# The maximum over partitions for the context scales: GpSimd all-reduce, or VectorE block transpose and a DRAM scratch

**Trace summary.** How to read it: one execution, slowest core, us unless ns; L and a number is a source line. 1 busy time by engine, 2 the same in 40 slices (tenths; PEclk the granted TensorE clock), 3 DMA queues, 4 the chain that set the end, 5 groups by cost and what they waited for, 6 DMA issues and landing times.

```text
span 7031.1 us, 101076 instructions
## 1 busy us (share of the span) xinstructions
PE 6519.9 (93%) x30883; PEld 5419.1 (77%) x30885; DVE 2122.5 (30%) x3479; ACT 1952.2 (28%) x3474; POOL 1879.5 (27%) x1907
## 2 busy tenths in 40 slices
PE   0666799988989999999999999999999999999998
PEld 0555678777778888888888888888888888888887
DVE  2777863511112221223222222132222323233121
ACT  2344432112112222223222223232232323233221
POOL 1433322255542222222222222222222222222221
PEclk9877899999999999999999999999999999999999
DMA  1122242223223343434333334343444435344232
GB/s 57 71 73 72 78 138 60 51 52 86 48 58 95 83 96 72 96 96 131 96 96 94 94 96 116 75 120 87 114 109 105 131 81 158 96 131 131 60 60 54
DMA packets 235017, 635.56 MB, mean 90 GB/s; under 512 B 45454, under 2 KB 45456, under 8 KB 234960
## 3 DMA queue, kind: packets, MB, share of 16 engines
q0 software_dynamic: 135888, 387.30, 25.7%
q1 hardware_dynamic: 99072, 247.62, 10.3%
HBM read 424.46 MB, written 210.34 MB: 90 GB/s over the span
## 4 chain that ended last, share of the span: by engine, by line
PE 78%; issue 8%; POOL 5%; DVE 4%; DMA 3%; ACT 1%; POOLq 0%; DVEq 0%; ACTq 0%
PE bank L1025 24%; PE bank L1027 24%; PE bank L1026 24%; PE bank L1020 4%; POOL slots L464 3%; DMA out_dram<-row_out,idx_s 3%; PE bank L1130 2%; ACT w_hi L499 1%; DVE w_raw L661 1%; DVE w_lo L679 1%; POOL w_raw L365 0%; POOL scr L394 0%; PE bank L1049 0%; DVE w_raw L747 0%; DVE amax L742 0%
## 5 line engine op out<-in xcount | busy, mean ns | idle before, releaser
L1025 PE MATMUL bank<-w_hi,xT_hi 128*128 128x512 f32 x5856 | 2343.2, 400 | 152.4 <-DVE xT_lo L765 143.1
L1027 PE MATMUL bank<-w_hi,xT_lo 128*128 128x512 f32 x5856 | 2302.4, 393 | 0.0
L1026 PE MATMUL bank<-w_lo,xT_hi 128*128 128x512 f32 x5856 | 2299.1, 393 | 0.0
L1025 PEld LDWEIGHTS bank<-w_hi,xT_hi 128*128 128x128 f32 x5856 | 1113.8, 190 | 381.5 <-DVE xT_lo L765 98.0
L1027 PEld LDWEIGHTS bank<-w_hi,xT_lo 128*128 128x128 f32 x5856 | 1111.7, 190 | 239.6
L1026 PEld LDWEIGHTS bank<-w_lo,xT_hi 128*128 128x128 f32 x5856 | 1115.3, 190 | 220.8
L422 POOL DMA_INDIRECT out_dram<-row_out,idx_s x334 | 543.5, 1627 | 2276.4 <-ACT row_out L585 2190.6
L1025 PE MATMUL bank<-w_hi,hT_hi 128*128 128x512 f32 x2672 | 1077.0, 403 | 5.9 <-issue 5.9
L1026 PE MATMUL bank<-w_lo,hT_hi 128*128 128x512 f32 x2672 | 1047.7, 392 | 0.0
L1027 PE MATMUL bank<-w_hi,hT_lo 128*128 128x512 f32 x2672 | 1047.5, 392 | 0.0
L804 DVE TENSOR_TENSOR hid<-bank,silu 128x512 f32<-128x512 f32 x334 | 230.5, 690 | 2559.8 <-PE bank L1027 2559.7
(11 more groups left out here) (174 smaller groups left out, 3999.6 us busy)
## 6 DMA issues: line engine op xcount, KB each, us to landing
w_raw<-in_L_ffn_w_gate_dram SPq DMA_DIRECT2D x32, 2048.0 KB, 9.6
w_raw<-in_L_ffn_w_up_dram SPq DMA_DIRECT2D x32, 2048.0 KB, 12.0
w_raw<-in_L_ffn_w_down_dram SPq DMA_DIRECT2D x32, 2048.0 KB, 7.9
tokens<-scr POOLq DMA_DIRECT2D x33, 512.0 KB, 4.2
w_raw<-in_ctx_dram SPq DMA_DIRECT2D x32, 512.0 KB, 4.4
w_raw<-in_x_dram SPq DMA_DIRECT2D x32, 512.0 KB, 3.5
out_dram<-row_out POOLq DMA_DIRECT2D x32, 512.0 KB, 2.9
idx_g<-slots POOLq DMA_DIRECT2D x337, 1.0 KB, 3.5
```

What stands on the lines that cost most here:

```text
L1025: pe.matmul(dst, xs[0], ws[0], start=first, stop=False)
L1026: pe.matmul(dst, xs[0], ws[1], start=False, stop=False)
L1027: return pe.matmul(dst, xs[1], ws[0], start=False, stop=last)
```

**Starting point.**

| what | before |
|---|---|
| time of the profiled execution | 7032.61 us |
| its span | 7031.1 us |
| TensorE, VectorE, ScalarE, GpSimd busy, share of the span | 93%, 30%, 28%, 27% |
| the same in the stretch 300 to 500 us (200 us) | 136.51, 145.84, 87.61, 74.45 us |
| granted TensorE clock, 300 to 500 us | 0.76 |
| granted TensorE clock, 950 to 7031 us | 0.99 |
| last context tile's maximum over partitions | at 770.7 us |
| one batch of 8 steps (ScalarE line L499 on the chain at 375.62, and again at 598.33 us) | 222.7 us |

**Computes.**

```python
def quant_act(x):        # one scale for each row and block of 128 columns
    xb = x.reshape(E, M, K // 128, 128)
    safe = jnp.maximum(jnp.max(jnp.abs(xb), axis=-1, keepdims=True), 1e-4)
    return ((xb * (448.0 / safe)).astype(float8_e4m3fn).astype(float32) * (safe / 448.0)).reshape(E, M, K)

def quant_weight(w):     # one scale for each block of 128 rows by 128 columns
    wb = w.reshape(E, N // 128, 128, K // 128, 128)
    safe = jnp.maximum(jnp.max(jnp.abs(wb), axis=(2, 4), keepdims=True), 1e-6)
    return ((wb * (448.0 / safe)).astype(float8_e4m3fn).astype(float32) * (safe / 448.0)).reshape(E, N, K)

x = x + jnp.einsum('emk,enk->emn', quant_act(layernorm(x)), quant_weight(ctx))
x = x + moe(layernorm(x))    # top 8 of 32 experts and a shared expert
```

**Modification.** GpSimd's all-reduce over partitions is gone. VectorE pads its 128x8 maxima to 128x32 with zeros, transposes them in blocks of 32x32, and reduces each row: partition 32r+k then holds the maximum of column block k over the 32 partitions of group r. The sync queue stores these 128 values to DRAM and loads all of them back into every partition, and VectorE reduces over the 4 groups.

```diff
+    ctx_max = nc.dram_tensor("ctx_max", [2, P], F32, kind="Internal").ap()
-        amax_c = sb("amax_c", [P, KB])
-        amax_all = [sb(f"amax_all{n}", [P, KB]) for n in range(2)]
+        amax_c = sb("amax_c", [P, 32])
+        amax_t = sb("amax_t", [P, 32])
+        amax_q = [sb(f"amax_q{n}", [P, 1]) for n in range(2)]
+        amax_b = [sb(f"amax_b{n}", [P, P]) for n in range(2)]
+        amax_all = sb("amax_all", [P, KB])
@@ loads(t), the sync queue; between the load of ctx and the load of x
+                m = c.lag(2)
+                if m.real():
+                    sp.wait_ge(s_amax_q, m.count(1, 1))
+                    sp.sem_inc(s_passed)
+                    with nc.allow_non_contiguous_dma(reason="one value per partition"):
+                        sp.dma_start(ctx_max[m.n:m.n + 1, :].rearrange("o p -> p o"), amax_q[m.n][:]).then_inc(s_amax_st[m.n], 16)
+                    after(sp, s_cinv, m.count(1, -1))
+                    sp.sem_inc(s_passed)
+                    sp.wait_ge(s_amax_st[m.n], m.half(16, 16))
+                    sp.sem_inc(s_passed)
+                    sp.dma_start(amax_b[m.n][:], ctx_max[m.n].partition_broadcast(P)).then_inc(s_amax_b[m.n], 16)
@@ pool_step(t)
-                if c.real():
-                    pool.wait_ge(s_amax, c.count(1, 1))
-                    after(pool, s_cinv, c.count(1, -1))
-                    pool.sem_inc(s_passed)
-                    pool.partition_all_reduce(amax_all[c.n][:], amax_c[:], P, RMAX).then_inc(s_amax_all, 1)
@@ context_scales(c), VectorE
-                    v.wait_ge(s_amax_all, c.count(1, 1))
-                    link(v.tensor_scalar(cinv[:, 0, :], amax_all[c.n][:], W_EPS, None, ALU.max))
+                    v.wait_ge(s_amax_b[c.n], c.half(16, 16))
+                    link(v.tensor_reduce(amax_all[:], amax_b[c.n].rearrange("p (r k) -> p k r", k=32)[:, 0:KB, :], AX_X, ALU.max))
+                    link(v.tensor_scalar(cinv[:, 0, :], amax_all[:], W_EPS, None, ALU.max))
@@ dve_step(t)
-                    after(v, s_amax_all, c.count(1))
-                    v.tensor_reduce(amax_c[:], v3(ring(cin, c), KB, P), AX_X, ALU.max, apply_absolute_value=True).then_inc(s_amax, 1)
+                    start(s_dve_cm, c.count(K_CM))
+                    link(v.tensor_reduce(amax_c[:, 0:KB], v3(ring(cin, c), KB, P), AX_X, ALU.max, apply_absolute_value=True))
+                    link(v.transpose(amax_t[:], amax_c[:]))
+                    after(v, s_amax_st[c.n], c.half(16))
+                    v.tensor_reduce(amax_q[c.n][:], amax_t[:], AX_X, ALU.max).then_inc(s_amax_q, 1)
@@ ahead of phase A, VectorE
+            v.memset(amax_c[:], 0.0).then_inc(s_zero, 1)
+            v.wait_ge(s_zero, 1)
```

More of the change, by code:

```diff
@@ L13 @@
 AX_X = mybir.AxisListType.X
-RMAX = bass.bass_isa.ReduceOp.max
 P = 128
@@ L122, in xattn_moe_program @@
         s_sqrt = [sem("s_sqrt0"), sem("s_sqrt1")]
-        s_amax = sem("s_amax")
-        s_amax_all = sem("s_amax_all")
+        s_zero = sem("s_zero")
+        s_amax_t = sem("s_amax_t")
+        s_amax_q = sem("s_amax_q")
+        s_amax_st = [sem("s_amax_st0"), sem("s_amax_st1")]
+        s_amax_b = [sem("s_amax_b0"), sem("s_amax_b1")]
         s_cinv = sem("s_cinv")
@@ L155, in xattn_moe_program @@
         s_dve_ctx = sem("s_dve_ctx")
+        s_dve_cm = sem("s_dve_cm")
         s_dve_cs = sem("s_dve_cs")
@@ L663, in rounding_step @@
                 return v.tensor_scalar(dst, dst, 2.0 ** -6, 1.5 * 2.0 ** 20, ALU.max, ALU.mult)
-            K_CS, K_C, K_Q, K_P, K_R = 1, 2, 13, 2, 4
+            K_CM, K_CS, K_C, K_Q, K_P, K_R = 2, 1, 3, 13, 2, 4
             def split_lo(c, parts, before):
@@ L704, in dve_step @@
                     v.wait_ge(s_cin[c.n], c.half(16, 16))
-                    after(v, s_amax_all, c.count(1))
-                    v.tensor_reduce(amax_c[:], v3(ring(cin, c), KB, P), AX_X, ALU.max, apply_absolute_value=True).then_inc(s_amax, 1)
+                    start(s_dve_cm, c.count(K_CM))
[3 more added lines that the diff above has]
+                    v.tensor_reduce(amax_q[c.n][:], amax_t[:], AX_X, ALU.max).then_inc(s_amax_q, 1)
+                    assert chain[2] == K_CM, chain
                 z = c.lag(2)
```

**Outcome.** Run time stayed within half a per cent, up by 0.5%.

The changed kernel takes 7063.33 us (median of 5 runs, 7060.29 to 7068.54) against 7029.73 us before: a ratio of 1.005 with a 95% interval of 1.0036 to 1.0065, so it is slower by 0.5%, and the forecast was faster by 1.7%.

A forecast was written before the change was run, and what follows sets the result against it. GpSimd was taken to bound the first stage, roughly 790 us, with VectorE and TensorE limiting next. Savings of 45, 60 and 12 us made 117 us, hence 6912 us; predicted 6910 us, 8 times in 10 between 6860 and 6970.

The forecast's parts named there:

- The step that failed: Path to the scales, first stage: two small transfers in series take 5.5 to 7 us; VectorE resumes as now or 1 us later.
- GpSimd set the pace: First stage: in-order GpSimd limits each step; the change takes some 13 us a step off it.
- the sum: First stage: 45 us off context steps, 60 off plain ones, 12 off low-part steps; together 117 us, giving 6912 us.
- a step of context alone: First stage, 8 steps where only the context is prepared: from 15.8 to about 10 us, 45 us off.
- a plain step: Three later batches, 18 of 24 steps, those without VectorE building low parts: from 24.3 to about 21 us, 60 us off.
- The named way to the other side: Small transfers queue behind 512 KB loads: round trip 13 us, plain step 27 us, kernel about 7090 us; chance of slower 0.04.

**Why the prediction was wrong.**

**Main cause.** The new path to the scales is a store and a load in series, and the store, 128 pieces of 4 B side by side in 512 B of DRAM, lands in 8.0 us (median). With the load's 4.0 us the trip takes 12 us, where the all-reduce let VectorE go on 6.7 us after the maximum. With the same 512 B stored as four rows of 128 B, and nothing else but one more transpose of 0.21 us, the store landed in some 1.5 to 3 us and the kernel took 6905.9 us (ratio to before 0.9832). That one form separates a gain of 1.7% from a loss of 0.5%. The 128 pieces of 4 B set 512 B apart landed in 2.8 us, so what is slow is neither the number nor the size of the pieces alone, but small pieces in one stretch.

**The step that failed** is a term that was mis-sized: the forecast took the 3.5 us in which a 1 KB transfer lands, and put the store and the load together at 5.5 to 7 us. The measured sum is 12 us, 8.0 of it the store. The row of 3.5 us was a load from DRAM, issued on GpSimd's queue; a store of another form, on another queue, was priced by its number of bytes. In the step that was read, VectorE resumes 13.2 us after it starts its maximum, against 7.9 us before: 5.3 us later, where the forecast said no more than 1 us.

**Right: GpSimd set the pace, and its relief is large.** The forecast read 13 us of GpSimd a step from the gaps around the all-reduce, though the profile marks it with 0.4 us. With the all-reduce gone and nothing in its place (a constant for the maximum) the experts began at 769.8 us and not at 963.0: 193.2 us for 32 steps. Not all of it is GpSimd's, for the constant also spares VectorE its wait for the all-reduce, 121.9 us in all before. But with the four rows VectorE still waits 84.1 us for its maxima, and the experts begin at 832.6 us, 130.4 us earlier than before the change. In the changed kernel GpSimd starts its addition 3.6 us after VectorE's maximum starts, not 15.1 us.

**Right: the sum, for a trip of the assumed length.** It said 10 us for a step of context alone, 21 us for a plain step, 6912 us in all. With the store in four rows the trip took 4.3 to 6.5 us, close to the 5.5 to 7 assumed, and the steps measured 11.0 us ((85.34 - 30.30) / 5) and 20.7 us, the kernel 6905.9 us. The forecast took 45 us off the context steps and 72 off the later ones; the first rebuild of the context (the first `w_hi<-scr,cscale`) came 46.4 us earlier (115.6 us, 162.0 before) and the rest of the first stage was some 84 us shorter. With the slow store the steps measured 17.5 and 25.7 us, longer than the 15.8 and 24.3 us before: 8 times 1.7 and 18 times 1.4 make 39 us, near the 33.6 us that the kernel lost.

**The named way to the other side was near in size and wrong in its cause.** It said a trip of 13 us and a plain step of 27 us, 7090 us, and gave it a chance of 0.04. Measured were a trip of 12 us, 25.7 us and 7063.3 us. It blamed a queue behind the 512 KB loads. With the load of the context issued behind the two small transfers the store still took 7.2 us and the kernel 7066.6 us. Its chance was set too low because only that cause was weighed, not the plain possibility that a store of single values side by side is slow in itself.

The Trainium skill, "DMA: Bandwidth & Descriptors", section "Specifications", gives 512 B as the smallest transfer for line rate and says that below this the engine does a read-modify-write. The traces show neither the read nor the rule as a bound for this case: 4 B pieces in one stretch took 8.0 us, but four pieces of 128 B took some 1.5 to 3 us and 128 pieces of 4 B set 512 B apart 2.8 us, all under 512 B too. The same page's section "Anatomy of one DMA" gives about 2.0 us of fixed cost for a transfer issued by GpSimd; by it two transfers would take some 4 us, an estimate, and the sync queue's 12 us here is far from it; the 4.3 to 6.5 us with the four rows is nearer.

**What to carry to other kernels.**

Price a small transfer by the form of its pieces, not by its bytes alone: one value from each of 128 partitions, stored side by side, took 8.0 us (median) where four rows of 32 values took some 1.5 to 3 us. Where VectorE can gather the values into a few rows first (one more block transpose, 0.21 us), do that before storing. And when a freed engine was the one that set the pace, add up the new path step by step from rows of the same kind: here it decided the sign, 193 us gained and 226 us given back.

**What the runs showed of the hardware.**

- The same 128 values of 4 B stored to DRAM take 8.0 us side by side in 512 B, 2.8 us when 512 B apart, and some 1.5 to 3 us as four rows of 128 B; 16 KB in 128 rows of 128 B take 2.8 us. The only slow case is the one in which all the small pieces fall into one stretch of 512 B.
- GpSimd's all-reduce over 128 partitions of 8 values is marked with 0.39 us (median). In the step that was read VectorE could go on only 6.7 us after the maximum, and GpSimd's next instruction began 7.2 us after the mark.
- The Trainium skill, "GPSIMD Engine Reference", section "When to use GPSIMD", names GpSimd for a reduction over partitions. In this kernel the reduction by VectorE transposes and a DRAM round trip, with the store as four rows, was 1.7% faster, and GpSimd's waiting additions began earlier; with the slow store it was 0.5% slower.
